# Fourth attention: scores as three float32r passes over halves of queries and keys, and projections in other steps

## The chip, the cores and the metric

The kernel runs on one core of one Trainium2 chip. Its time is device microseconds from the first to the last instruction of that core. Five engines work side by side and wait for one another by semaphores: PE (TensorE, matmuls), DVE (VectorE), ACT (ScalarE), POOL (GpSimd) and SP (which starts transfers).

## What is computed

A stack of four layers on two sequences of 512 tokens with 256 features. Each layer normalises `x`, runs an attention and a feed-forward part on the same normalised input, and adds `attention * silu(feed-forward)` to `x`. The change touches the attention of the fourth layer alone (layer index 3): 16 heads of 128 features, causal, in float32.

```python
k = jnp.einsum('ihd,bpd->biph', W_K, x)
q = jnp.einsum('ihd,bpd->biph', W_Q, x)
v = jnp.einsum('ihd,bpd->biph', W_V, x)
scores = jnp.einsum('biph,biqh->biqp', k, q)
mask = jnp.tril(jnp.ones((pos, pos), dtype=x.dtype))
masked = scores * mask - jnp.float32(10000000000.0) * (1.0 - mask)
attn = jax.nn.softmax(masked / jnp.sqrt(jnp.float32(d_head)), axis=-1)
z = jnp.einsum('biqp,biph->biqh', attn, v)
...
out = jnp.einsum('df,bqf->bqd', W_O, z_flat)
```

## The kernel before

Each engine has its own instruction list, written out by hand; what stands later in a list runs later on that engine. The fourth attention is `attention3` of each engine. It runs through 16 heads (`body(i, last)`), each in eight steps `v` = 0 to 7. A step is one tile of 128 queries: steps 0 to 3 belong to the first sequence (b = 0), steps 4 to 7 to the second (b = 1). Tile t of a sequence attends to t + 1 blocks of 128 keys, so the widths of a step's work are 128, 256, 384 and 512, twice per head.

In a step PE does, in this order: `turn` (transposes of the normalised probabilities of this step's tile, t + 1 of them, line 1139), `scores` of the tile four steps on (line 1135: one float32 matmul of width 128(t + 1), which the profile counts as two), a projection if the table `KV3_STEPS` has one for this step, and, in steps 3 and 7, `values` (line 1144, four float32 matmuls, eight in the profile).

A projection makes the queries, keys or values of the next head: q or k of one sequence (line 1328, six matmuls of width 512) or two value tiles for two heads at once (line 1323, twelve of width 256). They are already float32r: GpSimd has split the weights into a rounded high half and the low rest (lines 759 and 760), the input is split too, and three products high*low, low*high, high*high are added in PSUM. All projections inside the loop write to one PSUM bank, `PS[7]`; `project` waits until the projection before has been copied out of it (semaphore `pj_used`). ACT copies q and v out (`store_projection`, lines 1808 and 1575), DVE copies k (`store_k`, line 2357).

The other engines follow the same steps in their own order. DVE in step v: `normalise` of tile v + 2 (a reciprocal and line 2350), `maximum` of tile v + 4 (line 2286, reads the scores in PSUM), then `store_k` if this step projects k. ACT in step v: `exponent` of tile v + 3 (line 1729), in steps 0 and 4 the copy of the finished values out of PSUM (`store_output`), then `store_projection` of the step before, then `store_pt` (the transposed probabilities, which `values` reads). In the code `done3` counts when a projection is stored, and `PJ3` lists the projections in order.

The table of steps before is

```python
KV3_STEPS = {1: ("q", 0), 3: ("k", 0), 4: ("v", 0), 5: ("q", 1), 6: ("k", 1), 7: ("v", 1)}
```

The last head has no projection, and the one before it none of values. Ahead of the loop the first projections run for both sequences (`N_FIRST3`), with the first four scores between them.

Of the kernel before, what the change touches and what calls it, by code (L numbers as in the profile page):

```python
# [63 lines left out]
def build(nc, W, out):  # L64
    ctx = ExitStack()
    with ctx:
# [13 lines left out]
        def plain(x):  # L80
            return x.bitcast(F32)
# [194 lines left out]
        def split_weight(name, inside, first, n):  # L276
# [8 lines left out]
        vv3 = [[x[:, 1024 * b:1024 * b + 1024].rearrange("p (t e) -> p t e", t=TPB) for b in range(B)]  # L285
               for x in (R2[:, 2048:4096], XN[:, :, :].rearrange("p m d -> p (m d)"))]
        h3s = rounded("h_parts", "R1", 0, [NH, TOK])[:, :, 0:SEQ].rearrange("p (s m) t -> p s m t", s=2)
        h3f = [ptf[:, 512 * i:512 * i + 512] for i in range(4)]
# [23 lines left out]
        CORE_A = ("s_ps", "nm", "e_ready", "p_ready", "pt_ps", "pt_sb", "o_ps", "o_used", "pj_ps")  # L312
        corea = [{k: sem(f"{k}_{l + 2}") for k in CORE_A + (() if l == 0 else ("pj_used", "w_parts"))} for l in range(2)]
        wq_in, wk_in, wv_in = sem("wq_in"), sem("wk_in"), sem("wv_in")
# [60 lines left out]

        KV3_STEPS = {1: ("q", 0), 3: ("k", 0), 4: ("v", 0), 5: ("q", 1), 6: ("k", 1), 7: ("v", 1)}
        PJ3 = [(kind, b, 0, half) for b in range(B) for kind, half in (("q", 0), ("k", 0), ("v", 0), ("v", 1))]
# [18 lines left out]
        def done3(kind, b, i, half=0):  # L396

            return PJ3.index((kind, b, i, half)) + 2
        GROUP = NH // KV2
        STEPS2 = NH * TILES  # L400
# [172 lines left out]
        def _(pool):  # L573
# [198 lines left out]
            def split_v(i):  # L772
                if i >= 2:
                    pool.wait_ge(ca["pj_ps"], PJ3.index(("v", 1, i - 1, 1)) + 1)
                split(raw_v[min(i, 1)], wv3[min(i, 1)], wv_in, KV2, i)

            pool.wait_ge(corea[0]["o_ps"], NH * B)
            split_q(0)
            split_k(0)
            split_v(0)  # L780
            ln_rstd(3)
            pool.wait_ge(ffn[2]["y_ps"], NT)
            split_q(1)
            split_k(1)
            split_v(1)
            for i in range(2, NH):
                split_q(i)
                split_k(i)
                if i % 2 == 1 and i // 2 + 1 < NH // 2:
                    split_v(i // 2 + 1)  # L790
            for k in range(2):
# [12 lines left out]
        def _(pe):  # L804
# [498 lines left out]
            def attention3():  # L1303
# [28 lines left out]
                def scores(n0, u):  # L1332

                    head, b = (n0 + u) // nt, u // TPB % B
                    pe.wait_ge(ca["pj_used"], max(done3("q", b, head), done3("k", b, head)))
                    pe.wait_ge(ca["e_ready"], n0 + u + 1)
                    score_tile(u, qs[b], ks[b]).then_inc(ca["s_ps"], 1)

# [232 lines left out]
        def _(act):  # L1571
# [206 lines left out]
            def attention3():  # L1778
# [18 lines left out]
                def store_projection(e):  # L1797

                    kind, b, i, half = PJ3[e]
                    bank = PS[6 + e % 2] if e < N_FIRST3 else PS[7]  # L1800
                    if kind != "k":
                        act.wait_ge(ca["pj_ps"], e + 1)
                        act.wait_ge(ca["pj_used"], e + 1)
                        if kind == "v":
                            copy(vv3[i % 2][b][:, 2 * half:2 * half + 2, :].rearrange("p t e -> p (t e)"), bank[:, :])\
                                .then_inc(ca["pj_used"], 1)
                        else:
                            nc.scalar.mul(qs[b], bank[:, :], DH ** -0.5).then_inc(ca["pj_used"], 1)

# [167 lines left out]
        def _(dve):  # L1977
# [359 lines left out]
            def attention3():  # L2337
# [14 lines left out]
                def store_k(e):  # L2352
                    kind, b, i, half = PJ3[e]
                    if kind == "k":
                        dve.wait_ge(ca["pj_ps"], e + 1)
                        dve.wait_ge(ca["pj_used"], e + 1)
                        cp(ks[b], PS[6 + e % 2 if e < N_FIRST3 else 7][:, :]).then_inc(ca["pj_used"], 1)

# [418 lines left out]
```

## Time and profile before

| what | value |
|---|---|
| time, median of 3 runs | 1247.24 us (1245.38 to 1252.27) |
| the profiled execution, span | 1247.1 us |
| PE busy | 1157.1 us, 93% |
| DVE busy | 732.1 us, 59% |
| ACT busy | 591.5 us, 47% |
| POOL busy | 209.1 us, 17% |
| stretch of the fourth attention's loop, 845 to 1138 us | 293 us, PE 287.63 busy, DVE 137.59, ACT 159.53, POOL 42.84 |

The profile shows one execution. A line of a timeline gives start, length, engine, source line, operation, what it writes and reads, the shape, a count, and in brackets how long the engine was idle before it and who released it. The length of a matmul holds its latency through the array, so neighbours overlap; what a matmul costs in a stream is the distance from its start to the next one's. Where two shapes of one line are merged, the first shape is shown. PE can run at two clocks; the page and the windows give the granted share.

### The profile page before, as it was taken

Reading aid. Unit: us, or ns where it says so; the run is one execution under the profiler, and the core shown is the slowest. Engines: PE = TensorE matmul, PEld = TensorE weight load, DVE = VectorE, ACT = ScalarE, POOL = GpSimd, SP = SyncE. Lnnn points to the kernel's source line nnn. Section 1 sums busy time; section 2 is a strip of 40 time slices with the busy share of each in tenths; the row PEclk is TensorE's granted clock in tenths of the full one; section 3 lists DMA queues with packets and bytes.
Section 4 is the critical chain, followed back from the end, with each engine's and each line's share of the span. In section 5 each row is a group of like instructions: output and inputs, shape, how many; then the busy total and the mean of one; then the engine's idle time right before and its main releaser. Section 6 shows DMA issues by size and latency. Waiting matters only on the chain.

```text
span 1247.1 us, 18476 instructions
## 1 busy us (share of the span) xinstructions
PE 1157.1 (93%) x6276; PEld 788.9 (63%) x6276; DVE 732.1 (59%) x2037; ACT 591.5 (47%) x1465; POOL 209.1 (17%) x262
## 2 busy tenths in 40 slices
PE   5989988988999978999999999999999999999999
PEld 4644444523267555666667668877777777776887
DVE  3878726846244378889898853335444444446574
ACT  2735562677822223555555542415555555555140
POOL 3240023521500421010100012010212021110000
PEclk9979999999999998999999999999999999999999
DMA  9001100050222400000000020220000000000001
GB/s 262 5 3 48 49 30 1 18 172 1 101 76 74 169 0 18 14 13 13 13 5 10 9 85 9 80 85 9 26 18 18 17 26 18 18 9 2 0 1 34
DMA packets 26896, 48.66 MB, mean 39 GB/s; under 512 B 3774, under 2 KB 20126, under 8 KB 25734
## 3 DMA queue, kind: packets, MB, share of 16 engines
q1 hardware_dynamic: 24070, 38.13, 9.5%
q0 software_dynamic: 2736, 9.37, 2.6%
q8 instruction: 52, 0.85, 0.3%
q14 instruction: 38, 0.31, 0.1%
HBM read 40.36 MB, written 9.19 MB: 40 GB/s over the span
## 4 chain that ended last, share of the span: by engine, by line
PE 73%; DVE 16%; ACT 6%; issue 4%; POOL 1%; DMA 1%; SPq 0%; ACTq 0%; DVEq 0%; POOLq 0%
PE bank L1144 9%; PE bank L1135 8%; PE bank L1328 8%; PE bank L1139 5%; PE bank L1373 4%; PE bank L1242 4%; PE bank L1323 4%; PE bank L1203 3%; PE bank L1481 2%; PE bank L1037 2%; PE bank L1048 2%; PE bank L1532 2%; PE bank L1499 2%; DVE R L2319 2%; PE bank L957 1%
## 5 line engine op out<-in xcount | busy, mean ns | idle before, releaser
L2286 DVE CUSTOM_DVE_ANT_0 bank<-bank,mask_row 128x128 f32<-128x128 f32 (+3 forms) x256 | 126.8, 496 | 148.4 <-PE bank L1135 147.9
L1575 ACT COPY R<-bank 128x512 f32<-128x512 f32 (+5 forms) x175 | 94.9, 555 | 217.3 <-PE bank L1144 123.5
L1729 ACT ACTIVATE R<-bank,nm 128x128 f32<-128x128 f32 (+3 forms) x256 | 136.3, 532 | 116.4 <-DVE nm L2286 115.2
L1135 PE MATMUL bank<-R 128*128 128x512 f32 (+3 forms) x384 | 135.3, 437 | 0.0
L1139 PE MATMUL bank<-identf,R 128*128 128x128 f32 x640 | 113.0, 276 | 8.4 <-DVE R L2303 8.2
L1575 ACT COPY PT<-bank 128x128 f32<-128x128 f32 (+3 forms) x256 | 108.5, 425 | 24.5 <-PE bank L1139 24.5
L1139 PEld LDWEIGHTS bank<-identf,R 128*128 128x128 f32 x640 | 79.8, 142 | 39.8 <-DVE R L2303 22.3
L1144 PE MATMUL bank<-PT,R 128*128 128x512 f32 (+3 forms) x256 | 74.7, 435 | 5.6 <-ACT PT L1575 5.6
L1144 PEld LDWEIGHTS bank<-PT,R 128*128 128x128 f32 x256 | 47.5, 189 | 34.9 <-issue 15.4
L2188 DVE TENSOR_REDUCE W<-bank 128x1 f32<-128x128 f32 (+3 forms) x128 | 57.0, 485 | 17.8 <-PE bank L913 16.9
L1135 PEld LDWEIGHTS bank<-R 128*128 128x128 f32 x384 | 58.9, 193 | 1.7 <-DVE R L2319 1.1
L2303 DVE TENSOR_SCALAR R<-R,erec 128x128 f32<-128x128 f32 (+3 forms) x128 | 56.4, 441 | 5.2
L1683 ACT ACTIVATE PT<-bank 128x512 f32<-128x512 f32 (+3 forms) x128 | 45.9, 436 | 25.4 <-PE bank L946 25.0
L1373 PE MATMUL bank<-W,R 128*128 128x256 f32 x256 | 55.8, 379 | 0.4 <-ACT R L1575 0.4
L1242 PE MATMUL bank<-W,R 128*128 128x256 f32 x256 | 55.8, 379 | 0.4 <-ACT R L1575 0.4
L2350 DVE TENSOR_SCALAR R<-R,erec 128x128 f32<-128x128 f32 (+3 forms) x128 | 52.8, 413 | 5.1
L1242 PEld LDWEIGHTS bank<-W,R 128*128 128x128 f32 x256 | 48.4, 190 | 7.1 <-issue 0.6
L1373 PEld LDWEIGHTS bank<-W,R 128*128 128x128 f32 x256 | 48.4, 190 | 7.1 <-issue 0.6
L1729 ACT ACTIVATION_READ_ACCUMULATOR R<-bank,nm 128x1 f32 x256 | 50.4, 197 | 0.0
L1037 PE MATMUL bank<-R 96*128 96x512 bf16 x128 | 40.7, 391 | 8.9 <-ACT PT L1696 4.7
L1135 PE MATMUL bank<-W,R 128*128 128x128 f32 (+3 forms) x128 | 45.1, 434 | 0.0
L759 POOL CAST wq_high<-W 128x256 fp32r<-128x256 f32 x15 | 6.0, 397 | 217.3 <-PE bank L1328 217.3
(374 smaller groups left out, 2553.0 us busy)
## 6 DMA issues: line engine op xcount, KB each, us to landing
W<-in_wq SPq DMA_DIRECT2D x32, 128.0 KB, 2.0
W<-in_wo SPq DMA_DIRECT2D x2, 2048.0 KB, 8.2
W<-in_egu SPq DMA_DIRECT2D x1, 2816.0 KB
W<-in_wk SPq DMA_DIRECT2D x20, 128.0 KB, 2.0
R<-xg SPq DMA_DIRECT2D x5, 512.0 KB, 4.5
yg<-R SPq DMA_DIRECT2D x5, 512.0 KB, 3.1
W<-in_wa SPq DMA_DIRECT2D x2, 1024.0 KB, 5.7
W<-in_wb SPq DMA_DIRECT2D x2, 1024.0 KB, 6.9
```

Source lines behind the costliest of these rows:

```text
L1037: mm(PS[score_bank1(n)][:, :], kstk[0:KQ, g, b * SEQ + j * P:b * SEQ + (j + 1) * P], qstk[0:KQ, g * GH + h, b * SEQ:(b + 1) * SEQ], start= ...
L1135: return mm(PS[u % 4][:, 0:n], q[:, t * P:n], k[:, 0:n], start=True, stop=True)
L1139: ins = tr(PS[4 + u % 2][:, j * P:(j + 1) * P], Pr[u % 4][:, j * P:(j + 1) * P], identf[:, :])
L1144: ins = mm(PS[6][:, j * P:SEQ], v[:, j, :], PT[:, slot, j, j * P:SEQ], start=j == 0, stop=j == TPB - 1)
L1242: ins = mm(PS[OUT_BANK2[m]][:, 0:D], OT23[:, k, m * P:(m + 1) * P], wo23[:, k, :], start=k == 0, stop=k == NH - 1)
L1328: ins = mm(bank[:, :], w[:, c, :], x[:, c, b * SEQ:(b + 1) * SEQ], start=c == 0 and k == 0, stop=c == DC - 1 and k == 2)
L1373: ins = mm(PS[OUT_BANK3[m]][:, 0:D], OT23[:, k, m * P:(m + 1) * P], wo23[:, k, :], start=k == 0, stop=k == NH - 1)
L1575: return nc.scalar.copy(dst, src)
L1729: return fn(Pr[c][:, 0:n], PS[c][:, 0:n], ACT.Exp, scale=-1.0, bias=nm[:, c:c + 1], accum_out=esum[:, c:c + 1])
L2188: dve.tensor_reduce(nmx[b][:, t, h:h + 1], PS[banks[i % len(banks)]][:, 0:(t + 1) * P], AX.X, ALU.max, negate=True).then_inc(smax_used, 1)
L2286: return dve.tensor_tensor_reduce(out=s[:, 0:n], in0=s[:, 0:n], in1=mask_row[:, SEQ - n:SEQ], scale=-1.0, scalar=-MASKED, op0=ALU.add, op1 ...
L2303: ts(p, p, erec[:, c:c + 1], None, ALU.mult).then_inc(ca["p_ready"], 1)
```

## The change

Queries and keys of the fourth attention are no longer stored where the score matmuls read them. ACT and DVE copy them to `q3_raw` and `k3_raw`, of which there is one each; GpSimd makes a rounded high half and the low rest of each (`qk_parts`: one copy and one subtraction of 128x512), and a score tile becomes three float32r matmuls over these halves, added in PSUM. `scores` waits for the halves (semaphore `qk_parts`) and no longer for the copies. `store_projection` and `store_k` wait until the halves of the q or k two places before are made, since these share the raw buffer. The projections move from steps 1, 3, 4, 5, 6, 7 to steps 0, 1, 2, 4, 5, 6. In GpSimd's list the halves of head i + 1 stand ahead of the weights of the head after it, and the first ones behind the normalisation's `ln_rstd(3)`.

```diff
--- before.py
+++ after.py
@@ -284,6 +284,11 @@
         raw_v = [x.rearrange("p (c n) -> p c n", c=DC) for x in (ptf[:, 2048:2560], W2[:, 6144:6656])]
         vv3 = [[x[:, 1024 * b:1024 * b + 1024].rearrange("p (t e) -> p t e", t=TPB) for b in range(B)]
                for x in (R2[:, 2048:4096], XN[:, :, :].rearrange("p m d -> p (m d)"))]
+        q3_raw, k3_raw = W2[:, 6656:7168], W2[:, 7168:7680]
+        q3 = [tuple(rounded(f"q3_{part}_{b}", "R2", 1024 * k + 512 * b, [SEQ]) for k, part in enumerate(("high", "low")))
+              for b in range(B)]
+        k3 = [tuple(rounded(f"k3_{part}_{b}", "R2", 4096 + 1024 * k + 512 * b, [SEQ]) for k, part in enumerate(("high", "low")))
+              for b in range(B)]
         h3s = rounded("h_parts", "R1", 0, [NH, TOK])[:, :, 0:SEQ].rearrange("p (s m) t -> p s m t", s=2)
         h3f = [ptf[:, 512 * i:512 * i + 512] for i in range(4)]
         y3 = ptf[:, 2048:4096].rearrange("p (m d) -> p m d", m=NT)
@@ -310,7 +315,7 @@
         coreb = [{k: sem(f"{k}_{l}") for k in
                   ("st_ps", "pb_ready", "pv_ps", "oe_ready", "tk_ps", "otok_done", "vs_ready")} for l in range(2)]
         CORE_A = ("s_ps", "nm", "e_ready", "p_ready", "pt_ps", "pt_sb", "o_ps", "o_used", "pj_ps")
-        corea = [{k: sem(f"{k}_{l + 2}") for k in CORE_A + (() if l == 0 else ("pj_used", "w_parts"))} for l in range(2)]
+        corea = [{k: sem(f"{k}_{l + 2}") for k in CORE_A + (() if l == 0 else ("pj_used", "w_parts", "qk_parts"))} for l in range(2)]
         wq_in, wk_in, wv_in = sem("wq_in"), sem("wk_in"), sem("wv_in")
         xl_ready, parts_2 = sem("xl_ready"), sem("parts_2")
         rope_mul, qk_ready, v_ready = sem("rope_mul"), sem("qk_ready"), sem("v_ready")
@@ -373,7 +378,7 @@
             return n % 3 if n < N_SINGLE1 else (n + 2) % 4
 
 
-        KV3_STEPS = {1: ("q", 0), 3: ("k", 0), 4: ("v", 0), 5: ("q", 1), 6: ("k", 1), 7: ("v", 1)}
+        KV3_STEPS = {0: ("q", 0), 1: ("k", 0), 2: ("v", 0), 4: ("q", 1), 5: ("k", 1), 6: ("v", 1)}
         PJ3 = [(kind, b, 0, half) for b in range(B) for kind, half in (("q", 0), ("k", 0), ("v", 0), ("v", 1))]
         N_FIRST3 = len(PJ3)
         EVENT3 = {}
@@ -396,6 +401,12 @@
         def done3(kind, b, i, half=0):
 
             return PJ3.index((kind, b, i, half)) + 2
+        QK3 = [e for e, x in enumerate(PJ3) if x[0] != "v"]
+
+        def parts3(kind, b, i):
+
+            return QK3.index(PJ3.index((kind, b, i, 0))) + 1
+
         GROUP = NH // KV2
         STEPS2 = NH * TILES
 
@@ -774,20 +785,38 @@
                     pool.wait_ge(ca["pj_ps"], PJ3.index(("v", 1, i - 1, 1)) + 1)
                 split(raw_v[min(i, 1)], wv3[min(i, 1)], wv_in, KV2, i)
 
+            def qk_parts(kind, b, i):
+
+                e = PJ3.index((kind, b, i, 0))
+                pool.wait_ge(ca["pj_used"], e + 2)
+                raw, (high, low) = (q3_raw, q3[b]) if kind == "q" else (k3_raw, k3[b])
+                own(pool.tensor_copy(high[:, :], raw))
+                pool.tensor_tensor(low[:, :], raw, plain(high[:, :]), ALU.subtract).then_inc(ca["qk_parts"], 1)
+
             pool.wait_ge(corea[0]["o_ps"], NH * B)
             split_q(0)
             split_k(0)
             split_v(0)
             ln_rstd(3)
             pool.wait_ge(ffn[2]["y_ps"], NT)
+            pool.wait_ge(s_ready, NT * 3)
+            qk_parts("q", 0, 0)
+            qk_parts("k", 0, 0)
             split_q(1)
             split_k(1)
             split_v(1)
-            for i in range(2, NH):
-                split_q(i)
-                split_k(i)
-                if i % 2 == 1 and i // 2 + 1 < NH // 2:
-                    split_v(i // 2 + 1)
+            qk_parts("q", 1, 0)
+            qk_parts("k", 1, 0)
+            for i in range(1, NH):
+                qk_parts("q", 0, i)
+                qk_parts("k", 0, i)
+                qk_parts("q", 1, i)
+                qk_parts("k", 1, i)
+                if i + 1 < NH:
+                    split_q(i + 1)
+                    split_k(i + 1)
+                    if i % 2 == 0 and i // 2 + 1 < NH // 2:
+                        split_v(i // 2 + 1)
             for k in range(2):
                 pool.wait_ge(row_max, k + 1)
                 pool.partition_all_reduce(small[:, 34 + k:35 + k], small[:, 32 + k:33 + k], P,
@@ -1332,9 +1361,14 @@
                 def scores(n0, u):
 
                     head, b = (n0 + u) // nt, u // TPB % B
-                    pe.wait_ge(ca["pj_used"], max(done3("q", b, head), done3("k", b, head)))
+                    pe.wait_ge(ca["qk_parts"], parts3("k", b, head))
                     pe.wait_ge(ca["e_ready"], n0 + u + 1)
-                    score_tile(u, qs[b], ks[b]).then_inc(ca["s_ps"], 1)
+                    t = u % TPB
+                    n = (t + 1) * P
+                    (qh, ql), (kh, kl) = q3[b], k3[b]
+                    for i, (q, k) in enumerate(((qh, kl), (ql, kh), (qh, kh))):
+                        ins = mm(PS[u % 4][:, 0:n], q[:, t * P:n], k[:, 0:n], start=i == 0, stop=i == 2)
+                    ins.then_inc(ca["s_ps"], 1)
 
                 def turn(n0, u):
                     pe.wait_ge(ca["p_ready"], n0 + u + 1)
@@ -1805,7 +1839,9 @@
                             copy(vv3[i % 2][b][:, 2 * half:2 * half + 2, :].rearrange("p t e -> p (t e)"), bank[:, :])\
                                 .then_inc(ca["pj_used"], 1)
                         else:
-                            nc.scalar.mul(qs[b], bank[:, :], DH ** -0.5).then_inc(ca["pj_used"], 1)
+                            if QK3.index(e) >= 2:
+                                act.wait_ge(ca["qk_parts"], QK3.index(e) - 1)
+                            nc.scalar.mul(q3_raw, bank[:, :], DH ** -0.5).then_inc(ca["pj_used"], 1)
 
                 def store_output(head, b, unit):
                     act.wait_ge(ca["o_ps"], unit + 1 + 2)
@@ -2354,7 +2390,9 @@
                     if kind == "k":
                         dve.wait_ge(ca["pj_ps"], e + 1)
                         dve.wait_ge(ca["pj_used"], e + 1)
-                        cp(ks[b], PS[6 + e % 2 if e < N_FIRST3 else 7][:, :]).then_inc(ca["pj_used"], 1)
+                        if QK3.index(e) >= 2:
+                            dve.wait_ge(ca["qk_parts"], QK3.index(e) - 1)
+                        cp(k3_raw, PS[6 + e % 2 if e < N_FIRST3 else 7][:, :]).then_inc(ca["pj_used"], 1)
 
                 def body(i, last):
                     for v in range(TILES):
```

On PE, steps 0 and 1 of a steady head before: a transpose, the scores of width 128, two transposes, the scores of width 256, and the projection of q for the next head (`wq_high`, `wq_low`: halves of its weights).

```order
L1139 MATMUL bank<-identf,R 128x128
L1135 MATMUL bank<-R 128x128
L1139 MATMUL bank<-identf,R 128x128 x2
L1135 MATMUL bank<-R 128x256
L1328 MATMUL bank<-x_low,wq_high 128x512
L1328 MATMUL bank<-x_high,wq_low 128x512
L1328 MATMUL bank<-x_high,wq_high 128x512
L1328 MATMUL bank<-x_low,wq_high 128x512
L1328 MATMUL bank<-x_high,wq_low 128x512
L1328 MATMUL bank<-x_high,wq_high 128x512
```

The same place after, from the middle of the projection of q (step 0) to the first of k (step 1). `q_high_77` and its like are the halves of q and k of the first sequence.

```order
L1357 MATMUL bank<-x_low,wq_high 128x512
L1357 MATMUL bank<-x_high,wq_low 128x512
L1357 MATMUL bank<-x_high,wq_high 128x512
L1168 MATMUL bank<-identf,R 128x128 x2
L1370 MATMUL bank<-k_low_82,q_high_77 128x256
L1370 MATMUL bank<-k_high_81,q_low_78 128x256
L1370 MATMUL bank<-k_high_81,q_high_77 128x256
L1357 MATMUL bank<-x_low,wk_high 128x512
L1357 MATMUL bank<-x_high,wk_low 128x512
L1357 MATMUL bank<-x_high,wk_high 128x512
L1357 MATMUL bank<-x_low,wk_high 128x512
```

The projection of q now stands in step 0 and that of k in step 1, with two transposes and the three passes of a 256-wide score tile between them.

On PE, step 3 before: four transposes, the scores of width 512, the projection of k, and the first two matmuls of `values`.

```order
L1139 MATMUL bank<-identf,R 128x128 x4
L1135 MATMUL bank<-R 128x512
L1328 MATMUL bank<-x_low,wk_high 128x512
L1328 MATMUL bank<-x_high,wk_low 128x512
L1328 MATMUL bank<-x_high,wk_high 128x512
L1328 MATMUL bank<-x_low,wk_high 128x512
L1328 MATMUL bank<-x_high,wk_low 128x512
L1328 MATMUL bank<-x_high,wk_high 128x512
L1144 MATMUL bank<-PT,R 128x512
L1144 MATMUL bank<-PT,R 128x384
```

Step 3 after: the same transposes, the three passes, and the four matmuls of `values`.

```order
L1168 MATMUL bank<-identf,R 128x128 x4
L1370 MATMUL bank<-k_low_82,q_high_77 128x512
L1370 MATMUL bank<-k_high_81,q_low_78 128x512
L1370 MATMUL bank<-k_high_81,q_high_77 128x512
L1173 MATMUL bank<-PT,R 128x512
L1173 MATMUL bank<-PT,R 128x384
L1173 MATMUL bank<-PT,R 128x256
L1173 MATMUL bank<-PT,R 128x128
```

No projection stands between the transposes and `values` any more; those of this sequence lie in steps 0, 1 and 2.

On POOL, two heads before: the halves of the weights of q and k, twice.

```order
L759 CAST wq_high<-W 128x256
L760 TENSOR_TENSOR wq_low<-W,wq_high 128x256
L759 CAST wk_high<-W 128x256
L760 TENSOR_TENSOR wk_low<-W,wk_high 128x256
L759 CAST wq_high<-W 128x256
L760 TENSOR_TENSOR wq_low<-W,wq_high 128x256
L759 CAST wk_high<-W 128x256
L760 TENSOR_TENSOR wk_low<-W,wk_high 128x256
```

One head after: q and k of the first sequence, q and k of the second, and then the weights of q and k.

```order
L793 CAST q_high_77<-W 128x512
L794 TENSOR_TENSOR q_low_78<-W,q_high_77 128x512
L793 CAST k_high_81<-W 128x512
L794 TENSOR_TENSOR k_low_82<-W,k_high_81 128x512
L793 CAST q_high_79<-W 128x512
L794 TENSOR_TENSOR q_low_80<-W,q_high_79 128x512
L793 CAST k_high_83<-W 128x512
L794 TENSOR_TENSOR k_low_84<-W,k_high_83 128x512
L770 CAST wq_high<-W 128x256
L771 TENSOR_TENSOR wq_low<-W,wq_high 128x256
L770 CAST wk_high<-W 128x256
L771 TENSOR_TENSOR wk_low<-W,wk_high 128x256
```

Eight instructions of 128x512 come to each head, ahead of the four that were there.

## Rows read from the trace of the kernel before

**Rows 1.** The page, share of the chain that ended last, by engine
```profile
PE 73%; DVE 16%; ACT 6%; issue 4%; POOL 1%; DMA 1%; SPq 0%; ACTq 0%; DVEq 0%; POOLq 0%
```

**Rows 2.** The chain of waits, loop of attention 3 (start us, us, what)
```profile
1107.67 1.62 PE bank L1328 x6
...
1115.21 0.22 PE bank L1135 x2
1115.43 1.44 PE bank L1323 x12
1116.87 0.22 PE bank L1139 x2
...
1120.24 1.43 PE bank L1328 x6
...
1124.39 2.17 PE bank L1144 x8
...
1127.80 1.62 PE bank L1328 x6
```

**Rows 3.** Timeline of PE, steps 1, 5, 6 of one head
```profile
885.12 0.38 PE L1139 MATMUL bank<-identf,R 128*128 128x128 f32 x2
...
886.20 0.47 PE L1328 MATMUL bank<-x_low,wq_high 128*128 128x512 f32 x1 [0.27 <-ACT XN L1575]
886.51 0.40 PE L1328 MATMUL bank<-x_high,wq_low 128*128 128x512 f32 x1
...
895.24 0.38 PE L1139 MATMUL bank<-identf,R 128*128 128x128 f32 x2
...
896.47 0.39 PE L1328 MATMUL bank<-x_high,wq_low 128*128 128x512 f32 x1
...
900.04 0.60 PE L1139 MATMUL bank<-identf,R 128*128 128x128 f32 x4
```

**Rows 4.** Timeline of ACT, same head
```profile
895.44 0.59 ACT L1575 COPY R<-bank 128x512 f32<-128x512 f32 x1 [0.58 <-PE bank L1323]
895.92 0.38 ACT L1575 COPY PT<-bank 128x256 f32<-128x256 f32 x1
```

**Rows 5.** Timeline of DVE, same head
```profile
889.52 0.35 DVE L2350 TENSOR_SCALAR R<-R,erec 128x256 f32<-128x256 f32 x1
...
900.24 0.69 DVE L2357 COPY R<-bank 128x512 f32<-128x512 f32 x1 [0.80 <-PE bank L1328]
...
901.03 0.59 DVE L2350 TENSOR_SCALAR R<-R,erec 128x256 f32<-128x256 f32 x1
```

**Rows 6.** Timeline of PE, last two heads
```profile
1126.38 0.27 PE L1139 MATMUL bank<-identf,R 128*128 128x128 f32 x1
...
1140.28 1.02 PE L1135 MATMUL bank<-R 128*128 128x512 f32 x2
...
1143.40 0.27 PE L1139 MATMUL bank<-identf,R 128*128 128x128 f32 x1
```

**Rows 7.** Timeline of ACT, step 7 of the last head but one
```profile
1140.48 0.59 ACT L1575 COPY PT<-bank 128x512 f32<-128x512 f32 x1 [0.53 <-PE bank L1139]
```

**Rows 8.** POOL's instructions by line and shape (count, busy us, mean ns, idle)
```profile
L760 POOL TENSOR_TENSOR wv_low<-W,wv_high 128x512 fp32r<-128x512 f32 x7 | 8.9, 1270 | 0.6
...
L759 POOL CAST wv_high<-W 128x512 fp32r<-128x512 f32 x7 | 4.3, 612 | 9.1 <-PE bank L1323 9.1
```

**Rows 9.** Timeline of POOL, that head
```profile
900.74 0.73 POOL L760 TENSOR_TENSOR wk_low<-W,wk_high 128x256 fp32r<-128x256 f32 x1
```

**Rows 10.** Timeline of POOL and PE, ahead of the loop
```profile
828.95 1.03 POOL L591 TENSOR_TENSOR rstd<-rstd,mhalf 128x4 f32<-128x4 f32 x1
...
831.18 2.32 PE L1135 MATMUL bank<-R 128*128 128x128 f32 x8
...
834.94 1.30 PE L816 MATMUL bank<-identf,XN 128*128 128x128 f32 x8 [1.44 <-DVE XN L1999]
```

**Rows 11.** Windows of PE ahead of the loop (us, busy, clock, DMA, GB/s)
```profile
838.50:839.50 1.00, 1.00 (x4) 0.50 0.00 0
```

## The prediction

> **What bounds the kernel now.** I read the chain of waits first: by engine it is PE for 73% of the span [rows 1], and in the loop of the fourth attention it holds almost nothing but PE's own instructions, from one projection of q to the one a head later 20.13 us (1107.67 to 1127.80) [rows 2]. So a head lasts as long as PE's stream and the waits in it. The stream: 20 transposes of 0.11 = 2.2 us; eight score tiles, 0.22 at 128 columns, and 2.17 for the four widths as `values` has them too, so 0.43 at 256 and 4.3 in all; four projections of q and k of 1.39 (six matmuls at 0.23; 1.43 with the change of weights) = 5.6; two of v of 1.44 = 2.9; twice `values` = 4.3 [rows 2]. That is 19.3, and some 0.9 us of a head are waits.
>
> The timelines show where. In step 1 PE is done with two transposes and the 256-wide scores at 885.12 + 0.22 + 0.43 = 885.77, but the second matmul of q starts at 886.51, its first so in effect at 886.28: 0.51 us lost, to ACT's copy of v, behind which `PS[7]` comes free. In step 5 the same sum gives 895.89 against 896.24: 0.35 lost [rows 3]. That makes 0.86. The release has a fixed length: the projection of v ended on PE at 895.24, ACT's copy began 0.20 later and took 0.59 [rows 4], and q ran 1.00 after v's end. For k, DVE's copy begins 0.20 after the projection (900.04 to 900.24) and takes 0.69 [rows 5], so with the same 0.21 behind it 1.10. PE loses whatever of this 1.00 or 1.10 it has no other work for.
>
> **The score passes.** Each float32 score tile becomes three float32r matmuls. Such a matmul costs 0.23 at 512 columns and 1.44 / 12 = 0.12 at 256 [rows 2], so about 0.175 at 384, the mean. Three passes: 0.69, 0.53, 0.36, where float32 at 0.215 for each 128 columns costs 0.86, 0.65, 0.43. No row shows a float32r matmul of 128 columns. If time fell with the width it were 0.06 a pass, 0.18 for three; if it cost what a float32 tile of that width costs, 0.22 a pass, 0.65 for three. The nearest rows are half a float32 score of 128 (0.11) and the float32r matmul of 256 (0.12), which both bring their own weights. I take 0.12, so 0.36. A head's four tiles of one sequence then cost 1.94 for 2.17: 0.22 saved, 32 times 7.0 us in all, if PE had nothing to wait for.
>
> The Trainium skill, "TensorE: Matmul & The Clock Gate", section "LDWEIGHTS (loading the stationary operand)", has a weight load take its columns / 1.2 ns, an estimate of 107 ns for 128, which speaks against passes narrower than 256. By that rule three passes at 128 would come to 0.32, by falling time to 0.18, and the sum below to 1 or 5 us less; no run so far shows which.
>
> **The steps.** The projections now stand in steps 0, 1, 2 and 4, 5, 6. I walk half a head on PE, from the end of `values`.
> - Step 0: 0.11 + 0.36 + q 1.39 = 1.86. The bank has long been emptied of v (step 6), so the old loss of 0.51 goes.
> - Step 1: PE has 0.22 + 0.36 = 0.58 of work after q, and k may start 1.00 after it: 0.42 lost. With k 2.39.
> - Step 2: 0.33 + 0.53 = 0.86 after k, release 1.10: 0.24 lost. With v 2.54.
> - Step 3: no projection follows the scores now. `values` needs the copy of this step's transposes. In the last head but one, whose step 7 has no projection either, the transposes ended at 1140.28, ACT's copy began at 1140.48 and took 0.59, and `values` ran from 1143.40 - 2.17 = 1141.23 [rows 6, 7]: 0.95 after the transposes ended, which I count as 1.00 like the other releases. PE now has 0.69 to cover it, where before it had 0.86 + 1.39 or 1.44: 0.31 lost. ACT must also copy v first, which began 0.20 after v's end and let the next copy start 0.48 later [rows 4], at 0.68, where the transposes would let it begin at 0.44 + 0.20: 0.04 more. With `values` 0.44 + 0.69 + 0.35 + 2.17 = 3.65.
>
> Half a head is 10.44, a head 20.88 for 20.13: +0.75. The waits grow from 0.86 to 2 x (0.42 + 0.24 + 0.35) = 2.02, the passes give 0.44 back. Heads 0 to 13 have all projections: 14 x 0.75 = +10.5.
>
> **GpSimd.** One q or k costs it 0.61 for the copy and 1.27 for the rest [rows 8], 1.96 with the wait between. A head adds 7.5 us to some 3 of weights, in 20.9. The first need is k of the first sequence: its projection ends at 1.86 + 2.39 = 4.25, DVE's copy at 5.14, the halves at 7.2; the scores that read them come in step 4, at 10.44 + 0.11. So 3 us of cover: nothing is late, and the weights behind them have the steps to the next q. Of `store_projection`'s and `store_k`'s new waits each is for halves four steps old: nothing.
>
> What GpSimd does to DVE is less sure. `normalise` of 256 took 0.35 alone [rows 5] and 0.59 beside GpSimd's subtraction (900.74 to 901.47), ending just behind it [rows 5, 9]. So it waits for the other's end. In step 2 DVE normalises right behind the copy of k, at 0.79 after that copy's start [rows 5], which is when GpSimd's 0.61 copy of the same k begins. If DVE comes second, the maximum behind it and on ACT the exponential shift by up to 0.55. Counted from k's end, copy 0.89, normalise 0.35, maximum and exponential at 0.6 each like the copies make 2.44; the copy of v could begin at 0.86 + 0.24 + 1.44 + 0.20 = 2.74. So 0.3 is slack and 0.25 is lost in step 3 and in step 7: 14 x 0.5 = 7.0 us. If DVE comes first, nothing. I take half, 3.5.
>
> The Trainium skill, "SBUF — State Buffer", section "SBUF: two separate sides", calls the port pair that these two share an exclusive lock, held for a whole instruction, which the loser waits out. By that rule the sum holds 7.0 or 0, by who starts first; without a lock it holds 0. The 0.59 agrees with the rule.
>
> **Ends of the loop.** Ahead of it, the first scores ran from 831.18. GpSimd finishes `ln_rstd` at 829.98 [rows 10], and two times 1.96 later the halves are made: 834.0 with the release. The scores then end at 834.0 + 1.94 instead of 831.18 + 2.17, +2.6, and the normalisation that the next transposes wait for (DVE, PE idle until 834.94 [rows 10]) follows DVE's maxima of these scores, so all of it moves. At 838.5, after idle stretches, PE was granted 0.50, the 1.2 GHz level [rows 11]; the idle one ahead of the scores grows from 0 to 2.8, so more may run at half: 0 to 3 us, I take 0.8. Head 14 has no v: before it took 1143.40 - 1126.38 = 17.02 [rows 6]. There `values` now waits for the copy of k, normalise, maximum, exponential and the copy of the transposes in turn, 2.44 + 0.59 + 0.21 = 3.24 after k, where a projection lay between before: 2 x (4.25 + 3.24 + 2.17) = 19.3, +2.3. The last head loses nothing and gains 0.2.
>
> **Sum.** 10.5 + 3.5 + 2.6 + 0.8 + 2.3 - 0.2 = +19.5 on the profiled span of 1247.1, which is the median of 1247.24 within 0.2: 1266.6 us.
>
> **Rivals.**
> - The 128-wide pass costs 0.22: the passes then save nothing (0.65 + 0.36 + 0.53 + 0.69 = 2.23 for 2.17), and 30 tiles cost 0.29 more: 1275. For it: no row shows one. Against it: 0.12 at 256.
> - The waits grow by only half, since PE's real ends lie earlier than the profile models, and the ends cost little: +0.14 a head, 2 us, and 0 to 4 at the ends, 1249 to 1253. Against it: the same 1.00 shows with ACT free, twice.
> - Faster: the release is covered, so that only the two old waits remain and the passes' 7.0 us are kept: 1240. The place is step 1, and it decides at a wait before k of under 0.2 us, with none ahead of `values`. For it: ACT is busy only half the time. Against it: 0.58 of work against 1.00, by rows.
> - GpSimd becomes the bound: its halves reach the scores of steps 4 and 0 late. It needs 3 us of delay a half; each further one costs 30. Against it: 10.7 of 20.9 us busy. 1285 and more.
>
> **Chances.** The forecast with its own range of 1256 to 1272: 0.50. The dear narrow pass 0.20, half-grown waits 0.13, faster 0.08, GpSimd late 0.09. Both ends of the 128 pass (0.18 gives 5 us less, 0.65 nine more), of the meeting on DVE (3.5 either way) and of the clock lie in 1252 to 1280; outside remain most of the fast, the late, and part of the half-grown cases. A change of 0.5%, 6 us, is about what can be told from none here: faster 0.08, same 0.13, slower 0.79.
>
> **What would show it.** Right: between two q of one sequence 20.9 us; a wait of some 0.4 before k in steps 1 and 5, 0.2 before v, 0.3 to 0.6 before `values`; none before q. The three passes of a 256-wide tile at 0.36; the first scores near 834. Wrong: a head under 20.5 us, scores waiting for GpSimd, or narrow passes at 0.2 each.

## The result, and the profile after

The changed kernel takes 1266.45 us (median of 4 runs, 1264.02 to 1268.95), the kernel before 1246.57 beside it (4 runs, 1245.38 to 1252.27): a ratio of 1.0152, 95% interval 1.0124 to 1.018. It is slower, by about 1.5%. The prediction said 1266.6, in a range of 1252 to 1280.

By engine the chain that ended last has hardly changed [rows 1]:

```profile
PE 72%; DVE 15%; ACT 7%; issue 4%; POOL 1%; DMA 1%; SPq 0%; DVEq 0%; ACTq 0%; POOLq 0%
```

The loop is to be read step by step. The timeline of PE, half a head (start us, us, then engine, line, operation, tiles; in brackets the idle time ahead). L1168 are the transposes that begin a step, L1370 the score passes, L1357 the projections of q and k, L1352 those of v, L1173 the values:

```profile
888.74 0.27 PE L1168 MATMUL bank<-identf,R 128*128 128x128 f32 x1
888.91 0.27 PE L1370 MATMUL bank<-k_high,q_low 128*128 128x128 f32 x1
889.03 0.27 PE L1370 MATMUL bank<-k_high,q_high 128*128 128x128 f32 x1
889.14 0.45 PE L1357 MATMUL bank<-x_low,wq_high 128*128 128x512 f32 x1
...
890.58 0.38 PE L1168 MATMUL bank<-identf,R 128*128 128x128 f32 x2
...
891.04 0.28 PE L1370 MATMUL bank<-k_high,q_high 128*128 128x256 f32 x1
891.52 0.47 PE L1357 MATMUL bank<-x_low,wk_high 128*128 128x512 f32 x1 [0.21 <-ACT W L1844]
891.83 0.39 PE L1357 MATMUL bank<-x_high,wk_low 128*128 128x512 f32 x1
...
892.98 0.49 PE L1168 MATMUL bank<-identf,R 128*128 128x128 f32 x3
...
893.66 0.34 PE L1370 MATMUL bank<-k_high,q_high 128*128 128x384 f32 x1
894.02 0.36 PE L1352 MATMUL bank<-wv_high,x_low 128*128 128x256 f32 x1
894.22 0.28 PE L1352 MATMUL bank<-wv_low,x_high 128*128 128x256 f32 x1
...
895.52 0.60 PE L1168 MATMUL bank<-identf,R 128*128 128x128 f32 x4
...
896.42 0.40 PE L1370 MATMUL bank<-k_high,q_high 128*128 128x512 f32 x1
896.93 2.40 PE L1173 MATMUL bank<-PT,XN 128*128 128x512 f32 x8
899.16 0.27 PE L1168 MATMUL bank<-identf,R 128*128 128x128 f32 x1
```

From transposes to transposes the four steps take 1.84, 2.40, 2.54 and 3.64 us, half a head 10.42. Counted as for [rows 3], from the start of the second matmul behind a wait less one matmul's time, 0.44 is lost before k (scores done at 891.16, k in effect at 891.60) and 0.27 before v. The values start 0.28 late (896.65 to 896.93) and then run 2.40, where without a wait they run 2.32 (the best kernel below), so they lose some 0.35. Nothing is lost before q, and from 848 to 1120 us PE waits for GpSimd nowhere. The other engines of that half head, ACT and then DVE and POOL (`nm` is the row maximum, `PT` the copy of the transposes, the ACT copies to `R` and `XN`, here and below, are of v):

```profile
895.20 0.58 ACT L1763 ACTIVATE R<-bank,nm 128x384 f32<-128x384 f32 x1 [1.21 <-DVE nm L2322]
...
895.77 0.58 ACT L1609 COPY R<-bank 128x512 f32<-128x512 f32 x1
896.24 0.60 ACT L1609 COPY PT<-bank 128x512 f32<-128x512 f32 x1
```

```profile
893.18 0.69 DVE L2395 COPY W<-bank 128x512 f32<-128x512 f32 x1 [1.34 <-PE bank L1357]
893.98 0.65 DVE L2386 TENSOR_SCALAR R<-R,erec 128x128 f32<-128x128 f32 x1
894.55 0.55 DVE L2322 CUSTOM_DVE_ANT_0 bank<-bank,mask_row 128x384 f32<-128x384 f32 x1
```

```profile
893.94 0.61 POOL L793 CAST k_high<-W 128x512 fp32r<-128x512 f32 x1 [0.53 <-DVE W L2395]
```

The values follow the copy of the transposes, which follows the copy of v (895.77), which follows v's end on PE by 0.25, 0.05 more than in [rows 4]. And the normalise of 128 columns ends 0.08 after GpSimd's cast ends: it came second, and took 0.65.

Ahead of the loop PE waits for GpSimd's halves of the first key, done at 830.03, and the clock falls. First GpSimd, then the timeline of PE, then windows of it (us, busy time and instructions, granted clock, share of the DMA engines, GB/s):

```profile
828.77 1.26 POOL L794 TENSOR_TENSOR k_low<-W,k_high 128x512 fp32r<-128x512 f32 x1
```

```profile
830.13 0.45 PE L1370 MATMUL bank<-k_low,q_high 128*128 128x128 f32 x1 [2.57 <-issue]
830.37 0.41 PE L1370 MATMUL bank<-k_high,q_low 128*128 128x128 f32 x1
830.59 0.41 PE L1370 MATMUL bank<-k_high,q_high 128*128 128x128 f32 x1
...
831.12 0.41 PE L1370 MATMUL bank<-k_high,q_low 128*128 128x256 f32 x1
831.33 0.41 PE L1370 MATMUL bank<-k_high,q_high 128*128 128x256 f32 x1
...
835.43 0.90 PE L845 MATMUL bank<-identf,XN 128*128 128x128 f32 x3 [1.44 <-DVE XN L2035]
```

```profile
826.00:830.00 4.00, 1.56 (x14) 0.93 0.64 274
830.00:835.00 5.00, 3.86 (x12) 0.50 0.21 56
835.00:838.80 3.80, 1.97 (x8) 0.50 0.28 69
838.80:843.00 4.20, 4.15 (x10) 0.50 0.00 0
```

The stage by its parts, in the profiled executions of all kernels told of here. A part ends at the transposes that begin the next (the first part begins with the first projection of q):

| kernel | ahead of the loop | heads 0 to 13 | head 14 |
|---|---|---|---|
| before | 19.64 | 281.39 | 17.02 |
| after | 24.96 | 292.24 | 19.85 |
| steps alone | 19.62 | 288.49 | 18.91 |
| passes alone | 24.87 | 288.08 | 17.54 |
| k in bank 6 | 24.98 | 284.24 | 19.28 |
| v in steps 3, 7 | 24.01 | 278.49 | 19.83 |
| first scores float32 | 18.06 | 292.21 | 19.85 |
| narrow halves | 23.70 | 291.27 | 19.13 |
| k in bank 6, narrow halves | 25.03 | 275.94 | 18.55 |
| three edits | 18.02 | 270.79 | 19.26 |
| three edits, DVE's order | 19.41 | 263.00 | 18.28 |
| the same, float32 scores | 19.44 | 269.74 | 18.43 |

So +5.3, +10.9 and +2.8; the last head, 7.25 for 7.36, gives 0.1 back. That is 18.9. The profiled spans differ by 15.1 only, as this execution of after reached the stage 3.8 us earlier, at 821.58 for 825.35, through stages that the change doesn't touch.

### The profile page after: what moved, and what is told of

Same layout as the page of the kernel before. It is cut to its first block, busy times and chain, and to the rows that moved or that the text cites. A ratio compares the mean times of both kernels' runs of the same rounds, so it can differ in the third digit from the quotient of the medians.

```text
span 1262.2 us, 18856 instructions
## 1 busy us (share of the span) xinstructions
PE 1159.6 (92%) x6400; PEld 802.8 (64%) x6404; DVE 759.5 (60%) x2037; ACT 595.0 (47%) x1465; POOL 329.1 (26%) x390
## 3 DMA queue, kind: packets, MB, share of 16 engines
q0 software_dynamic: 2736, 9.37, 2.6%
## 4 chain that ended last, share of the span: by engine, by line
PE 72%; DVE 15%; ACT 7%; issue 4%; POOL 1%; DMA 1%; SPq 0%; DVEq 0%; ACTq 0%; POOLq 0%
PE bank L1173 9%; PE bank L1357 8%; PE bank L1407 4%; PE bank L1271 4%; PE bank L1168 4%; PE bank L1352 4%; PE bank L1370 4%; PE bank L1164 3%; PE bank L1232 3%; PE bank L1515 2%; PE bank L1566 2%; PE bank L1533 2%; PE bank L1077 2%; PE bank L1066 2%; DVE R L2355 2%
## 5 line engine op out<-in xcount | busy, mean ns | idle before, releaser
L1168 PE MATMUL bank<-identf,R 128*128 128x128 f32 x640 | 112.6, 275 | 8.5 <-DVE R L2339 8.3
L1168 PEld LDWEIGHTS bank<-identf,R 128*128 128x128 f32 x640 | 79.3, 141 | 36.6 <-DVE R L2339 22.3
L2386 DVE TENSOR_SCALAR R<-R,erec 128x128 f32<-128x128 f32 (+3 forms) x128 | 82.4, 644 | 5.2
L1173 PE MATMUL bank<-PT,R 128*128 128x512 f32 (+3 forms) x256 | 75.9, 439 | 7.6 <-ACT PT L1609 5.9
L1173 PEld LDWEIGHTS bank<-PT,R 128*128 128x128 f32 x256 | 46.8, 189 | 42.6 <-issue 15.3
L2339 DVE TENSOR_SCALAR R<-R,erec 128x128 f32<-128x128 f32 (+3 forms) x128 | 56.3, 440 | 5.2
L793 POOL CAST q_high<-W 128x512 fp32r<-128x512 f32 x32 | 19.5, 610 | 137.7 <-ACT W L1844 137.7
L1370 PE MATMUL bank<-k_low,q_high 128*128 128x128 f32 (+3 forms) x128 | 50.7, 396 | 2.6 <-issue 2.6
L2395 DVE COPY W<-bank 128x512 f32<-128x512 f32 x32 | 22.1, 692 | 45.3 <-PE bank L1357 45.3
```

What stands on the lines that cost most here:

```text
L1168: ins = tr(PS[4 + u % 2][:, j * P:(j + 1) * P], Pr[u % 4][:, j * P:(j + 1) * P], identf[:, :])
L1173: ins = mm(PS[6][:, j * P:SEQ], v[:, j, :], PT[:, slot, j, j * P:SEQ], start=j == 0, stop=j == TPB - 1)
L1370: ins = mm(PS[u % 4][:, 0:n], q[:, t * P:n], k[:, 0:n], start=i == 0, stop=i == 2)
L2386: ts(p, p, erec[:, c:c + 1], None, ALU.mult).then_inc(ca["p_ready"], 1)
```

## The experiments

Theory T is the prediction's: PE loses where a projection has to wait for the copy that empties its bank, the values for the copy of the transposes, and the first scores for GpSimd; the passes themselves are cheap. Its rivals are that the narrow passes or GpSimd's work cost the time (G in the expectations). Each figure is the median, with its ratio to runs of before on the same chip.

**The steps alone**, on the kernel before:

```diff
-KV3_STEPS = {1: ("q", 0), 3: ("k", 0), 4: ("v", 0), 5: ("q", 1), 6: ("k", 1), 7: ("v", 1)}
+KV3_STEPS = {0: ("q", 0), 1: ("k", 0), 2: ("v", 0), 4: ("q", 1), 5: ("k", 1), 6: ("v", 1)}
```

> The kernel before with the new table of steps alone (0, 1, 2 and 4, 5, 6); scores stay one float32 product from the ACT and DVE copies, GpSimd has no halves to make. Theory T (TensorE loses where a projection waits for the copy that empties its bank, and the values for the copy of the transposes): half a head then waits about 0.37 us before k, 0.14 before v and 0.18 before the values, 1.4 a head against 0.86 before; 14 heads give +7, the head without v about +2: 1253 to 1258 us, 1255 as one number. Rival G (GpSimd's halves, or the narrow passes, cost the time): nothing changes, 1247.

Measured: 1255.94 us, ratio 1.0062 (1.0041 to 1.0084). As T has it; the heads grew by 7.1, the forecast was 7. By the table 9.0 of the 18.9 us are the steps' (7.1 in the heads, 1.9 in head 14), by the medians 8.4.

**The passes alone**: the changed kernel with the old table.

> The changed kernel with the table of steps of before (1, 3, 4 and 5, 6, 7): three passes over halves alone. Theory T: the first score of step 4 now waits for the halves of a key projected in step 3, about 0.7 us a head, the other waits stay as they were before, the passes give 0.44 a head back, the start costs its 5.3: 1258 to 1268, 1263 as one number. Rival S (only the new steps cost time, the halves are free apart from the start): 1247 + 5 - 6.6 = about 1246.

Measured: 1260.17 us, ratio 1.0086 (1.0062 to 1.0111). By the table 5.2 us are added ahead of the loop and 6.7 in the heads. PE's waits from 848 to 1120 us (us in total, times, longest) show what T named:

```profile
PE bank L1370 <- POOL k_low L794: 7.0, 13, 0.5
```

The old waits, for v, did not stay as they were, though T said so: the same view gives 3.2 and 2.7 us for 1.9 and 1.6 in the kernel before. In this order GpSimd's work does cost time. So neither half of the change wins by itself: where the key is projected late, its halves come late; where it is projected early, banks come free late.

**Another bank for k**, to take the waits on banks away:

```diff
+BANK3 = lambda e: 6 + e % 2 if e < 8 else 6 if PJ3[e][0] == "k" else 7
...
-bank = PS[6 + e % 2] if first else PS[7]
+bank = PS[BANK3(e)]
...
-pe.wait_ge(ca["pj_used"], e + 1)
+pe.wait_ge(ca["pj_used"], max(x for x in range(e) if BANK3(x) == BANK3(e)) + 2)
+if kind == "k":
+    pe.wait_ge(ca["o_used"], (i - 1) * B + b + 1)
```

The copies follow the bank, and the values, which share bank 6, wait until that k is copied out.

> The changed kernel, but the key projections of the loop go into the bank of the values (6) and no longer into the one that query and value projections share (7); waits follow the banks. Theory T: the waits before k (0.44 us) and before v (0.26) of each half head go, the one before the values (0.35) stays: 28 x 0.70 = -19.6, about -1 more in the head without v: 1243 to 1251, 1246 as one number. Rival G (GpSimd's work or its meetings with VectorE set the pace): the time goes into another wait, 1260 or more.

Measured: 1258.84 us, ratio 1.0074 (1.0045 to 1.0102). A miss for T, nearer to G: the waits before k and v went, but half a head fell by 0.29 only, to 10.13, and the one before the values grew. PE, ACT, then DVE:

```profile
874.71 0.49 PE L1169 MATMUL bank<-identf,R 128*128 128x128 f32 x3
...
877.90 0.40 PE L1373 MATMUL bank<-k_high,q_high 128*128 128x512 f32 x1
878.81 2.40 PE L1174 MATMUL bank<-PT,R 128*128 128x512 f32 x8 [0.51 <-ACT PT L1614]
```

```profile
876.92 0.58 ACT L1768 ACTIVATE R<-bank,nm 128x384 f32<-128x384 f32 x1 [1.21 <-DVE nm L2327]
...
877.50 0.58 ACT L1614 COPY XN<-bank 128x512 f32<-128x512 f32 x1
877.96 0.60 ACT L1614 COPY PT<-bank 128x512 f32<-128x512 f32 x1
```

```profile
874.91 0.69 DVE L2400 COPY W<-bank 128x512 f32<-128x512 f32 x1 [0.90 <-PE bank L1360]
...
875.71 0.65 DVE L2391 TENSOR_SCALAR R<-R,erec 128x128 f32<-128x128 f32 x1
876.28 0.55 DVE L2327 CUSTOM_DVE_ANT_0 bank<-bank,mask_row 128x384 f32<-128x384 f32 x1
```

The scores were done at 878.13, so 0.68 is lost. Followed back: copy of the transposes, copy of v, exponential (1.21 idle, for the maximum), maximum, normalise beside GpSimd, copy of k, end of k (874.71). That chain runs 4.10 us and PE's own work no longer covers it. Two kernels ask whether GpSimd's part in it matters, one made from the changed kernel and one from this. From head 1 on they leave out 480 of the 512 columns of GpSimd's work, so their scores are of old data and only their times are of use:

```diff
-own(pool.tensor_copy(high[:, :], raw))
+w = SEQ if i == 0 else 32
+own(pool.tensor_copy(high[:, 0:w], raw[:, 0:w]))
```

and the subtraction likewise.

> The changed kernel with GpSimd's two operations for each query and key cut to 32 of 512 columns from head 1 on (the other columns of the halves stay head 0's, so these scores are of old data); all waits stay. Theory T (TensorE waits for its own banks; GpSimd's work and its meetings with VectorE are hidden in the loop): 1263 to 1267, 1265 as one number. Rival G (GpSimd's work costs the time in the loop): most of the 20 us comes back, 1248 to 1256.

Measured: 1265.22 us, ratio 1.0126 (1.0093 to 1.0158). So in the changed kernel's fourteen heads GpSimd's work on these columns costs 1.0 us (292.24 to 291.27), and 0.7 in head 14.

> The kernel with key projections in bank 6, with GpSimd's operations cut to 32 of 512 columns from head 1 on (the other columns of the halves stay head 0's). In that kernel the wait before the values had grown from 0.28 to 0.68 us, behind a chain from the end of k: k's copy on VectorE, a normalise of 0.65 us beside GpSimd's cast, the row maximum, ScalarE's exponential, the copy of v, the copy of the transposes. Theory T2 (the meeting with GpSimd sits on that chain once the banks don't wait): the normalise falls to about 0.29, the values come about 0.25 us earlier in each half head: 30 x 0.25 = 7 us less than with full width, 1249 to 1254. Rival (the meeting is hidden there too): 1257 to 1260.

Measured: 1250.01 us, ratio 1.0015 (0.9998 to 1.0033): 8.8 less than with full width, 8.3 of it in the fourteen heads. DVE, then PE:

```profile
875.61 0.69 DVE L2401 COPY W<-bank 128x512 f32<-128x512 f32 x1 [0.90 <-PE bank L1361]
...
876.40 0.29 DVE L2392 TENSOR_SCALAR R<-R,erec 128x128 f32<-128x128 f32 x1
876.60 0.56 DVE L2328 CUSTOM_DVE_ANT_0 bank<-bank,mask_row 128x384 f32<-128x384 f32 x1
```

```profile
878.59 0.40 PE L1374 MATMUL bank<-k_high,q_high 128*128 128x512 f32 x1
879.22 2.40 PE L1175 MATMUL bank<-PT,R 128*128 128x512 f32 x8 [0.23 <-ACT PT L1615]
```

The normalise takes 0.29, the wait before the values falls from 0.68 to 0.40 (878.82 to 879.22), and half a head to 9.85. So the same work of GpSimd beside VectorE is nearly free while PE waits for banks, and worth 8 us as soon as it doesn't.

**v ahead of the values**:

```diff
-KV3_STEPS = {0: ("q", 0), 1: ("k", 0), 2: ("v", 0), 4: ("q", 1), 5: ("k", 1), 6: ("v", 1)}
+KV3_STEPS = {0: ("q", 0), 1: ("k", 0), 3: ("v", 0), 4: ("q", 1), 5: ("k", 1), 7: ("v", 1)}
```

and ScalarE's `store_projection` ahead of `store_output`.

> The changed kernel with the value projections in steps 3 and 7, ahead of the values product of that step, instead of 2 and 6; ScalarE takes the copy of the projection before that of the output. Theory T: v finds its bank empty (0.26 us less) and its 1.5 us hide the copy of the transposes (0.35 less), the wait before k (0.44) stays: 28 x 0.61 = -17: 1245 to 1254, 1249 as one number. Rival G: 1260 or more. Rival R (the copy of v is late for the next query projection, since it now ends only behind the values): part of it comes back, 1254 to 1262.

Measured: 1252.36 us, ratio 1.0041 (1.0024 to 1.0058). Half a head is 9.93: v's 1.5 us stand where PE waited for the transposes' copy, and v no longer follows k at once. k still waits, 0.44; of the other two waits some 0.12 is left, before the values.

**The first four score tiles in float32**:

```diff
+if n0 + u < TPB:
+    pe.wait_ge(ca["pj_used"], done3("k", b, head))
+    mm(PS[u % 4][:, 0:n], q3_raw[:, t * P:n], k3_raw[:, 0:n], start=True, stop=True)
```

GpSimd no longer makes the halves of these first queries and keys.

> The changed kernel, but the first four score tiles of head 0 (batch 0) are one float32 product from the two raw copies, so that TensorE no longer waits for GpSimd's halves there; all other scores stay three passes. Theory T: the 2.57 us wait ahead of the first scores goes, and with it the half clock in which the second batch's projections ran; the stretch from the first query projection to the loop falls from 24.96 us to about that of before, 19.64: 5 us less, 1259 to 1263, 1261 as one number. Rival C (the clock is low there whatever TensorE waits for): only the wait goes, 1263 to 1265.

Measured: 1261.01 us, ratio 1.0099 (1.0065 to 1.0133). The part ahead of the loop fell from 24.96 to 18.06, the loop kept its 292.2. The 18.06 are 1.6 below before, part of whose projections ran at 0.50 [rows 11]; here the windows of PE are at full clock throughout:

```profile
830.00:836.00 6.00, 3.82 (x19) 1.00 0.52 180
836.00:842.40 6.40, 5.69 (x36) 1.00 0.00 0
```

**The three edits together.**

> The changed kernel with three edits together: key projections in bank 6, value projections in steps 3 and 7 with their copy ahead of the output's, first four score tiles in float32. Theory T: none of the three waits (k 0.44, v 0.26, values 0.28) is left and the start costs nothing more; half a head falls from 10.42 us to about 9.5, against 10.05 before: 30 x 0.92 = -28 and -5 for the start: 1229 to 1240, 1233 as one number, faster than the kernel before. Rival G2 (the chain from k through VectorE, its meeting with GpSimd, ScalarE and the transposes' copy then sets the step): 1240 to 1250.

Measured: 1236.62 us, ratio 0.9915 (0.9887 to 0.9943), faster than before. Half a head is 9.63 to 9.65 in most and 9.73 in three, above the 9.5 of T: some 0.27 is still lost before the values, behind the chain that the kernel with k in bank 6 showed. So the last edit orders VectorE:

```diff
 normalise(i * nt, v + 2)
+if (i, v - 1) in EVENT3:
+    store_k(EVENT3[i, v - 1])
 maximum(i * nt, v + 4)
-if (i, v) in EVENT3:
-    store_k(EVENT3[i, v])
```

> The kernel with the three edits together, and VectorE's copy of k moved behind the normalise that follows it (before: k copy, normalise, maximum; now normalise, k copy, maximum). In the three-edit kernel the values still wait 0.28 us in a half head of 9.74, behind a normalise that comes after k's copy and beside GpSimd's cast (0.65 us). Theory T2 (that chain is what is left): the normalise runs while TensorE still computes k, the row maximum comes about 0.6 us earlier, no wait is left: 30 x 0.27 = 8 us less, 1226 to 1233, 1229 as one number. Rival (the chain's other links hold it, or the copy of k is now late): 1234 to 1241.

Measured: 1231.97 us, ratio 0.9864 (0.9819 to 0.9909), the best of all. Half a head is 9.37 and the values follow v without a gap:

```profile
872.93 0.28 PE L1353 MATMUL bank<-wv_high,x_high 128*128 128x256 f32 x1
873.05 2.32 PE L1172 MATMUL bank<-PT,R 128*128 128x512 f32 x8
```

Between these two the heads fell by 7.8 us, as forecast (8); the medians, taken on two chips, differ by 4.6, and the ratios to before by 0.5%, some 6. The meeting itself has moved, not gone: the 256-wide normalise now takes 1.36 on the mean of 28, for 0.35 in the float32 twin told of next, but nothing on PE waits behind it.

**What the passes are worth without waits.** The same order on the kernel before:

> The kernel before (scores in one float32 product, no halves, no GpSimd work for them) with the same order as the other kernel of this pair: key projections in bank 6, value projections in steps 3 and 7, VectorE's copy of k behind the normalise. The two differ in the three passes alone. Theory T (the passes are worth 0.22 us for each four tiles and nothing more): 30 x 0.22 = 6.6 us above the other: 1232 to 1239, 1235 as one number. Rival P (the passes are worth nothing, or cost): no more than the other.

Measured: 1238.45 us, ratio 0.992 (0.9899 to 0.9942), 6.5 above its twin on the same chip, and 6.7 by the fourteen heads. So where PE waits for nothing, three passes save what their rows say, 0.22 for four tiles. In the changed kernel they saved nothing. The transposes that begin the steps, in the kernel with the steps alone:

```profile
894.87 0.27 PE L1139 MATMUL bank<-identf,R 128*128 128x128 f32 x1
...
896.59 0.38 PE L1139 MATMUL bank<-identf,R 128*128 128x128 f32 x2
...
899.00 0.49 PE L1139 MATMUL bank<-identf,R 128*128 128x128 f32 x3
...
901.54 0.60 PE L1139 MATMUL bank<-identf,R 128*128 128x128 f32 x4
...
905.14 0.27 PE L1139 MATMUL bank<-identf,R 128*128 128x128 f32 x1
```

Half a head with float32 scores took 10.27 (1.72, 2.41, 2.54, 3.60 by steps), with the passes 10.42 (1.84, 2.40, 2.54, 3.64). Steps 1 and 2 are as long as the release of the bank and the projection behind it, however short the scores are, and step 0, the only one without a wait, holds the tile that is dearer in three passes. By the table the passes with their halves cost the fourteen heads 292.24 - 288.49 = 3.8 us, of which GpSimd's work is 1.0; step 0 alone, 28 times 0.12, makes 3.4.

## Why the prediction was right, and where not

- **The walk through half a head held.** Forecast 1.86, 2.39, 2.54, 3.65; measured 1.84, 2.40, 2.54, 3.64; a head 20.88 against 20.87. Waits before k 0.42 against 0.44, before v 0.24 against 0.27, before the values 0.35 against some 0.35. The releases of 1.00 and 1.10 came back as 1.02 (890.58 to 891.60) and 1.12 (892.98 to 894.10). The new waits for the raw buffers cost nothing, as forecast: k's copy still begins 0.20 behind its projection (892.98 to 893.18). The kernel with the steps alone and the two that take waits away confirm the cause.
- **The narrow pass**: 0.12 was chosen between 0.06 and 0.22; the starts 888.91, 889.03, 889.14 lie 0.12 and 0.11 apart, as far as matmuls of 256 columns (0.12, [rows 2]). The rival of 0.22 a pass falls. The rule of the Trainium skill ("TensorE: Matmul & The Clock Gate", section "LDWEIGHTS (loading the stationary operand)"), a weight load of its columns / 1.2 ns, gives an estimate of 0.107 for 128 columns, which is as near.
- **The meeting on VectorE was over-sized: 3.5 forecast, 1.0 shown by the narrow halves.** DVE came second, 0.04 behind GpSimd, and its 0.29 became 0.65, ending 0.08 behind GpSimd's cast. The rule of the Trainium skill that the shared port pair is an exclusive lock, which the loser waits out ("SBUF — State Buffer", section "SBUF: two separate sides"), agrees with that order, though DVE then needed 0.08 more and not its whole 0.29. The step let the shift be up to 0.55, which no row gives; 0.36 came. Against the step's own slack of 0.3 that leaves 0.06 a half head where 0.25 was taken for this case (28 of them: 1.7, and 1.0 was found); in the timeline the copy of v is 0.05 late. Taking the middle of 0 and 7 hid that the slack decides, and the slack only lasts while the bank waits do.
- **The start was under-sized: 2.6 for the wait and 0.8 for the clock forecast, 5.3 measured.** The wait was right: 2.57 idle, the first scores at 830.13, which is 833.9 by the time of before. The clock's price was some 2.7: the four score tiles took 3.66 us (830.13 to 833.79) at half clock for the 1.94 of the prediction, and the second batch's projections ran at 0.50 too. It lies inside the 0 to 3 that was given; the value taken did not follow from a row. The windows of before had shown the clock low behind an idle stretch [rows 11], so the score tiles behind a new idle stretch could have been priced at their double length: 1.94 more, where 1.72 came. The rest of the 2.7, about 1.0, falls by difference to the projections at 0.50.
- **Head 14**: 2.3 forecast, 2.8 measured. The forecast left the meeting on VectorE out here, where no slack hides it: the narrow halves take 0.7 off this head (19.85 to 19.13).
- **The sum** of 19.5 came near the 18.9 of the stage because 2.5 too much on VectorE and 2.4 too little for the clock and head 14 nearly cancel. That closeness is luck: the forecast is nearer to the median than its terms are to theirs.
- **"The passes give 0.44 a head back"** is right as bookkeeping only: the sum set it against waits counted with the shorter scores. Alone the passes are no gain in that kernel, as the pair of 10.27 and 10.42 shows.

Open: in four kernels without the wait for the halves (before, steps alone, the best one, its float32 twin) part of the second batch's projections ran at a clock of 0.50 ahead of the loop, and in two others (first scores float32, three edits) none did, with the same wait of 1.44 ahead of it. The best kernel's window there:

```profile
839.00:844.00 5.00, 4.53 (x15) 0.66 0.00 0
```

What decides this, about 1.4 us (19.41 against 18.02), wasn't settled.

## What to carry to other kernels

Where an engine waits on fixed releases, making its work between them cheaper buys nothing: first find each wait's length and the work that covers it, then place the work so that it covers the wait (here another bank, and the v projection in front of the values), and only then count a cheaper operation's gain. When a wait goes, follow the next one back through every engine: a meeting of two engines that cost 1 us while the wait hid it cost 8 when the wait was gone. And price a new idle stretch of TensorE with the matmuls that follow it, not with itself alone.

## What the runs showed of the hardware

- A float32r pass of 128 columns was no cheaper than one of 256: at the low clock both start 0.21 to 0.22 apart (830.37 and 830.59; 831.12 and 831.33), at the high clock 0.11 to 0.12.
- VectorE's normalise of 128 columns took 0.29 us in the kernel before (287 ns on the mean of 26) and 0.65 beside GpSimd's cast of 512 columns (651 ns on the mean of 26).
- TensorE was granted 0.50, its 1.2 GHz level, from 830 to 843 us, behind the idle stretch ahead of the first scores; in the kernel with float32 first scores, which lacks that stretch, it kept 1.00, its 2.4 GHz level, from 830 to 842.4 us. The wait of 2.6 us cost 5.3 against before and 6.9 against that kernel. By the table the part ahead of the loop took 23.70 to 25.03 in the six kernels with the wait and 18.02 to 19.64 in the six without.
